# Layers: the next half's first row ahead of the last weighing, the merge ahead of the third maximum, the input's high parts behind the third round's exponentials

**Profile.** How to read it: one execution, slowest core, us unless ns; L and a number is a source line. 1 busy time by engine, 2 the same in 40 slices (tenths; PEclk the granted TensorE clock), 3 DMA queues, 4 the chain that set the end, 5 groups by cost and what they waited for, 6 DMA issues and landing times.

```text
span 1104.5 us, 19529 instructions
## 1 busy us (share of the span) xinstructions
PE 1006.1 (91%) x7021; PEld 782.9 (71%) x7021; DVE 701.6 (64%) x1688; ACT 564.8 (51%) x1015; POOL 82.2 (7%) x144
## 2 busy tenths in 40 slices
PE   6999998997899998998998998998998997999998
PEld 3778678996566665665765765765775674899997
DVE  0866567776666666666666566566566565486875
ACT  0452455652355555555546546546546535675562
POOL 1011010000000100000001001001001001000000
PEclk9999999998599999999999999999999999899999
DMA  9300012222021031031031031031031120332200
GB/s 346 98 1 1 24 46 80 86 70 72 4 57 50 1 102 49 1 102 48 1 102 48 6 96 48 14 89 48 22 80 48 28 67 1 117 96 84 72 1 18
DMA packets 36079, 64.19 MB, mean 58 GB/s; under 512 B 7128, under 2 KB 22016, under 8 KB 35264
## 3 DMA queue, kind: packets, MB, share of 16 engines
q1 hardware_dynamic: 36032, 63.55, 20.1%
HBM read 41.19 MB, written 0.44 MB: 38 GB/s over the span
## 4 chain that ended last, share of the span: by engine, by line
PE 76%; DVE 10%; ACT 6%; issue 5%; DMA 1%; ACTq 0%; POOL 0%; SPq 0%; DVEq 0%
PE bank L714 11%; PE bank L968 11%; PE bank L1744 9%; PE bank L1690 8%; PE bank L1704 7%; PE bank L1663 5%; PE bank L1035 4%; PE bank L2269 3%; ACT probs L1802 3%; PE bank L1627 2%; PE bank L1640 2%; DVE minus_max L1931 2%; PE bank L1711 2%; PE bank L2270 2%; PE bank L328 1%
## 5 line engine op out<-in xcount | busy, mean ns | idle before, releaser
L1931 DVE TENSOR_REDUCE minus_max<-bank 96x2 fp32r<-96x576 f32 x288 | 211.8, 749 | 72.6 <-PE bank L1663 70.3
L1802 ACT ACTIVATE probs<-bank 96x576 f32<-96x576 f32 x288 | 170.5, 642 | 49.3 <-PE bank L1690 44.3
L1663 PE MATMUL bank<-qk_stack 127*96 127x288 f32 x576 | 163.3, 370 | 11.9 <-DVE minus_max L1931 7.1
L1690 PE MATMUL bank<-qk_stack 128*96 128x288 f32 x576 | 125.2, 325 | 25.1 <-ACT probs L1802 23.3
L1690 PEld LDWEIGHTS bank<-qk_stack 128*96 128x96 f32 x576 | 74.5, 164 | 89.6 <-ACT probs L1802 81.4
L1663 PEld LDWEIGHTS bank<-qk_stack 127*96 127x96 f32 x576 | 86.4, 169 | 49.1 <-DVE minus_max L1931 26.5
L714 PE MATMUL bank<-xT,w 128*128 128x288 f32 x384 | 111.0, 414 | 6.8 <-ACT xT L1769 6.8
L1744 PE MATMUL bank<-w,hidT 128*96 128x192 f32 x576 | 110.1, 328 | 0.7 <-ACT hidT L1809 0.7
L1704 PE MATMUL bank<-probs,v_ext 128*32 128x288 f32 x1152 | 100.7, 422 | 7.3 <-ACT probs L1802 7.3
L1744 PEld LDWEIGHTS bank<-w,hidT 128*96 128x96 f32 x576 | 89.2, 163 | 3.9 <-issue 2.8
L1809 ACT ACTIVATE hidT<-bank,m_cols 128x288 f32<-128x288 f32 x96 | 48.2, 502 | 80.9 <-PE bank L714 80.9
(11 more groups left out here) (344 smaller groups left out, 1880.5 us busy)
## 6 DMA issues: line engine op xcount, KB each, us to landing
qk_stack<-qk_parts SPq DMA_DIRECT2D x96, 216.0 KB, 3.5
w<-in_w SPq DMA_DIRECT2D x12, 576.0 KB, 4.8
w<-in_w_a SPq DMA_DIRECT2D x12, 384.0 KB, 4.5
patches<-in_patches SPq DMA_DIRECT2D x4, 1024.0 KB, 10.2
gate_up_w<-in_gate_up_a SPq DMA_DIRECT2D x8, 384.0 KB, 3.2
gate_up_w<-in_gate_up_b SPq DMA_DIRECT2D x16, 192.0 KB, 3.7
w<-in_w_b SPq DMA_DIRECT2D x16, 192.0 KB, 4.7
down_w<-in_down SPq DMA_DIRECT2D x8, 288.0 KB, 2.8
```

Source lines behind the costliest of these rows:

```text
L1663: last = nc.tensor.matmul(bank[0:TILE, 2 * (u % 2) + r, 0:TOK], qk_stack[0:SHIFT_ROW, b, 2 * g + r, 0, j * TILE:(j + 1) * TILE], qk_stack[ ...
L1690: last = nc.tensor.matmul(bank[0:TILE, 2 * (u % 2) + r, 0:TOK], qk_stack[:, b, 2 * g + r, 1, t * TILE:(t + 1) * TILE], qk_stack[:, b, 2 * ...
L1802: nc.scalar.activation(probs[0:TILE, u % 4, :, :], bank[0:TILE, 2 * (u % 2):2 * (u % 2) + 2, 0:TOK], ACT.Exp, scale=float(DH) ** -0.5).the ...
L1931: nc.vector.tensor_reduce(minus_max[:, j, 2 * g:2 * g + 2], bank[0:TILE, 2 * (u % 2):2 * (u % 2) + 2, 0:TOK], AX.X, ALU.max, negate=True). ...
```

**Starting point.**

- median of three runs: 1117.1 us
- the profiled execution's own time: 1106.28 us
- its span: 1104.5 us
- TensorE (PE) busy: 1006.1 us, 91%
- VectorE (DVE) busy: 701.6 us, 64%
- ScalarE (ACT) busy: 564.8 us, 51%
- mean granted TensorE clock: 0.979

**Computes.**

```python
scores = einsum('bshe,bthe->bhst', q, k) / sqrt(DH)
attn = softmax(scores, axis=-1)
out = out + einsum('bhst,bthd->bshd', attn, v)
h = layernorm(out)
h = gelu(h @ w1[l].T + b1[l])
out = out + (h @ w2[l].T + b2[l])
```

**Patch.** The last weighing of a half (k = 8) and the copy of its result (`collect`) are called from the next half, behind its row 0; TensorE waits ahead of that row until the 17th of the half's 18 exponentials is done (`row_free`). `turn_back`, `merge` and `norm` all follow row 1; before, `turn_back` followed row 0 and the others row 1. `input_parts` goes from the second round, behind its exponentials, to the third. Rounds are counted from 0 in the code: k = 2 becomes k = 3, and `exps` of round 3 then stands ahead of it on ScalarE.

```diff
@@ -1371,7 +1371,7 @@
         STEPS = QUADS * NT
         UNITS = 2 * STEPS
 
-        MERGE_AT, APPLY_AT, UP_AT, FIRST_SHIFT, DOWN_AT = 0, 3, 6, 12, 13
+        MERGE_AT, APPLY_AT, UP_AT, FIRST_SHIFT, DOWN_AT = 1, 3, 6, 12, 13
         QUERY_AT = 3
         DOWNS = 2 * NT
         SIDE = 6
@@ -1401,6 +1401,7 @@
             def merge(self, b, n, o): pass
             def warm(self, b, n, closing=False): pass
             def side_free(self, b, n): pass
+            def row_free(self, b, n): pass
             def up(self, b, n, m): pass
             def down(self, b, n, k, closing=False): pass
             def close_norm(self, b): pass
@@ -1413,6 +1414,8 @@
 
         def mlp(s, b, n, closing=False):
 
+            s.weigh(b, n, STEPS - 1)
+            s.collect(b, n, QUADS - 1)
             s.turn_back(b, n, QUADS - 1)
             s.merge(b, n, QUADS - 1)
             s.norm(b, n, 1)
@@ -1431,13 +1434,17 @@
 
             o = 1 - b
             for u in range(ROWS):
+                if u == 0 and mlp_of is not None:
+                    s.row_free(o, mlp_of)
                 s.row(b, n, u)
                 if u == FIRST_SHIFT:
                     s.shift(b, n, 0)
                 if mlp_of is not None:
+                    if u == 0:
+                        s.weigh(o, mlp_of, STEPS - 1)
+                        s.collect(o, mlp_of, QUADS - 1)
                     if u == MERGE_AT:
                         s.turn_back(o, mlp_of, QUADS - 1)
-                    if u == MERGE_AT + 1:
                         s.merge(o, mlp_of, QUADS - 1)
                         s.norm(o, mlp_of, 1)
                     if u == APPLY_AT:
@@ -1472,13 +1479,13 @@
                         s.apply(o, project_of, 0)
                         if o == 0:
                             s.weight_parts(project_of)
-                    if k == QUERY_AT - 1:
-                        s.input_parts(o, project_of)
                     if k in (QUERY_AT + 1, QUERY_AT + 2):
                         c = k - QUERY_AT - 1
                         for u in (2 * c, 2 * c + 1):
                             s.split(o, project_of, u)
                         s.stack(o, project_of, c)
+                    if k == QUERY_AT:
+                        s.input_parts(o, project_of)
                     if k in (QUERY_AT, QUERY_AT + 1):
                         for u in (2 * (k - QUERY_AT), 2 * (k - QUERY_AT) + 1):
                             s.query(o, project_of, u)
@@ -1491,14 +1498,15 @@
                         s.close_parts(o)
                     if k >= 5:
                         s.first_weights(k - 5)
-                s.weigh(b, n, k)
+                if k < STEPS - 1:
+                    s.weigh(b, n, k)
                 if project_of is not None and k == QUERY_AT - 2:
                     s.turn(o, project_of, 0)
                 if closing and k == 3:
                     s.close_turn(o)
                 if k >= NT and k % NT == 0:
                     s.merge(b, n, k // NT - 1)
-                if k % NT == NT - 1:
+                if k % NT == NT - 1 and k < STEPS - 1:
                     s.collect(b, n, k // NT)
 
         def begin(s):
@@ -1711,6 +1719,9 @@
                         last = nc.tensor.transpose(bank[0:TILE, 4 + o % 2, j * 128:(j + 1) * 128],
                                                    oT[:, o % 2, j * TILE:(j + 1) * TILE], ident[:, :])
                     last.then_inc(o_turned[b], 1)
+
+                def row_free(self, b, n):
+                    pe.wait_ge(probs_ready[b], n * UNITS + UNITS - 1)
 
                 def side_free(self, b, n):
                     pe.wait_ge(v_ready[b], n * NT + NT)
```

**Predicted.** The prediction took TensorE, 91% busy, to bound the eight layers. Its gains of 10.5 us at the change of halves and 8 us from the parts, put together as about 19 to 20 us, gave 1097 us, 80% range 1083 to 1108.

**Effect.**

| | before | after |
|---|---|---|
| median of 20 runs | 1112.58 us | 1100.23 us |
| lowest to highest | 1104.23 to 1122.96 us | 1078.17 to 1115.06 us |
| profiled execution, its span | 1106.28, 1104.5 us | 1093.06, 1091.1 us |
| PE busy | 1006.1 us, 91% | 1021.6 us, 94% |
| mean granted clock in the profile | 0.979 | 0.963 |

Executions of one kernel differ in how long TensorE's clock is granted at half rate; the ratio compares the faster executions of each kernel (before, those up to 1120.5 us), not those of one clock, and the ratio of the medians of all is 0.989. At a mean granted clock of 0.977 the kernel after took 1080.95 to 1081.41 us, and the kernel before, in a later series, 1105.23 us: 24 us less, or 2.2%.

What follows compares the result with a forecast made beforehand.

Steps and rivals of the forecast that it cites:

- Both mechanisms: Row 0 ahead of the last weighing, 10.5 us; the input's parts behind the third round's exponentials, 8 us.
- rows and merge: 0.7 us in each half, 10.5 us in all: Change of halves: one maximum, about 0.75 us, leaves the way to the merge; 0.7 us, times 15, saved.
- the copy may start 0.1 us later: Change of halves, VectorE: with row 0's maximum ahead, the copy of the last weighing's result may start 0.1 us later.
- Row 0 in TensorE's 0.47 us wait: Change of halves: row 0's 0.51 us fills TensorE's 0.47 us wait for the last exponentials ahead of the last weighing.
- 0.55 of the 1.00 us is kept, 8 us in all: Second to third round: TensorE's 1.00 us wait for scores goes; the query's wait leaves about 0.55 us, 15 times.
- The other forecast of this step: Third round: with the high parts behind its exponentials, TensorE's wait is gone and its next scores begin near 629.4.
- The slower way it named: Queries wait uncovered for all high and low parts, row 0's maximum holds the copy: some 0.9 us each half, 1131 us.

**Why the prediction came out as it did.**

It forecast 1097 us, and the median is 1100.23 us; that lies in the range of 1083 to 1108. Forecast and start made a ratio of 0.982 (1097 / 1117.1), within 2%; measured it is 0.974 (0.9691 to 0.9788), and 0.978 at one granted clock (1081 against 1105 us), both over 2%. Both mechanisms were right and both sizes too small. That the time came so near is in part luck. The gain was larger than forecast, but the median shows only 12.35 us of it (1112.58 to 1100.23), because many executions after ran at lower granted clocks than any before on record (0.962 to 0.948, against 0.964 or more); and the forecast took its gain off 1117.1 us, the median of three runs. It also added 10.5 and 8 us up to "19 to 20", which make 18.5.

The main cause of the gain is that two orders of calls held TensorE up in each half, and both are gone: two maxima on VectorE between the copy of the weighed result and the merge, and the high parts on ScalarE ahead of the third round's exponentials. The layers take 26.0 us less (634.4 to 608.4), a layer 78.52 in place of 82.01 us at full clock. The two parts were run alone: the input's parts moved alone gave a layer of 80.37 us, the order at the change of halves alone 80.17 us; together they account for all of it (1.65 + 1.85 of 3.49 us).

- The step "rows and merge: 0.7 us in each half, 10.5 us in all" was mis-sized: with this part alone a layer fell by 1.85 us, 0.92 in each half, 13.9 us over 15. It counted one maximum as 0.75 us off the way from the copy to the merge. Putting the copy back ahead of row 0's maximum cost 0.62 us in each half (a layer of 79.75 in place of 78.52 us), so the maximum is worth a little less. What was left out is 0.33 us: before, row 1 stood behind the transposes that wait for the copy, and the two maxima took 1.63 us and began 0.48 us after the copy's start; with the new order of TensorE alone they took 1.41 and began after 0.37. So 2.03 us between copy and merge became 1.08.
- The step "the copy may start 0.1 us later" was wrong: it starts 2.00 us after the last exponentials began, against 1.99. Row 0's maximum fits ahead of it.
- Row 0 in TensorE's 0.47 us wait moves nothing by itself: the last weighing still starts 1.24 us after the last exponentials began (1.23 before), and the copy starts behind that weighing. It counts only because rows 0 and 1 are then ready for VectorE.
- The step "0.55 of the 1.00 us is kept, 8 us in all" was mis-sized: with the parts moved alone a layer fell by 1.65 us, 0.82 in each half, 12.4 us over 15. The query was forecast 2.71 us after pT (631.0 - 628.29) and started after 2.41. The third round's exponentials ended 1.53 us after pT and not 1.71: they began 0.59 us after that round's scores (625.43 to 626.02), before these were done (0.74 us). And the high parts began 0.1 us before that end. The other forecast of this step held: TensorE's next scores start 1.05 us after pT, where 629.4 meant 1.11. The step also said nothing of VectorE: its copy of the weighed result now passes ahead of the low parts. With the low parts alone put back the layer took 80.55 us, more than the 80.17 with both put back, so the whole gain of this move needs that.
- The slower way it named, queries waiting uncovered for all high and low parts, did not show: the query's weight load waits for the first low part only, 0.24 us in the changed kernel.

Terms as measured: 13.9 + 12.4 = 26.3 us in 15 halves, against 18.5 forecast and 26.0 in the layers of the profile.

**What to carry to other kernels.**

Where every engine works its list in order, look at what stands between a result and the engine that waits for it: one 0.75 us maximum that nobody needed yet, placed ahead of a merge that everyone needed, cost 0.62 us in each half, though VectorE was idle a third of the time. When work is put later on one engine, move its partner on the other engine too: with only ScalarE's half moved, the gain was more than lost. And measure such a change by a period inside the trace, at one clock: layers repeat within 0.05 us, while whole runs spread over 37 us.

**What the hardware showed.**

The granted clock fell in single layers and not in others. The kernel with the parts moved alone has layers of 80.37 us and, twice, of 82.06 us. Busy times by stretch in one of the latter (the granted clock is the third figure from the end):

```profile
651.00:653.00 2.00, 1.70 (x11) 1.06 (x10) 1.92 (x4) 1.59 (x4) 1.41 (x1) 0.98 0.44 108
653.00:655.00 2.00, 2.00 (x6) 1.38 (x6) 0.39 (x1) 0.06 (x1) 0.00 (x0) 0.50 0.00 0
655.00:657.00 2.00, 2.00 (x9) 1.58 (x8) 0.75 (x1) 0.52 (x2) 0.00 (x0) 0.67 0.00 0
...
```

TensorE was busy 1.70 of the 2 us in which the clock began to fall (0.98). The like stretch one layer earlier in the same run was as busy, and the clock stayed at 1.00:

```profile
570.63:572.63 2.00, 1.70 (x10) 1.06 (x10) 1.92 (x4) 1.57 (x4) 1.41 (x1) 1.00 0.40 107
```

0.50 is 1.2 in place of 2.4 GHz. The fall cost 82.06 - 80.37 = 1.69 us each time. Why it falls there in some layers only is open. The Trainium skill, TensorE: Matmul & The Clock Gate, section "Part 1: The HAM clock gate (the "warmup" mystery)", lists 1.2 and 2.4 GHz as the gate's two states; the stretches of 0.50 and 1.00 agree, and 0.67 lies between them, a stretch in which the clock rose.
